# A graph network with edge lists: the slot columns rounded up to pairs instead of twenties

**Profile.** One profiled execution on the slowest core, in us unless ns is written; L12 is line 12 of the kernel. 1 busy time (PEld: TensorE's weight loads), 2 busy tenths in 40 slices (PEclk: granted clock), 3 DMA queues, 4 the chain that ended last, 5 costly groups with the idle time before them and its releaser, 6 DMA issues. The chain is left out here.

```text
span 6561.1 us, 95168 instructions
## 1 busy us (share of the span) xinstructions
PE 5051.6 (77%) x22209; PEld 3790.9 (58%) x22209; DVE 3822.5 (58%) x14518; ACT 2745.4 (42%) x8472; POOL 3840.1 (59%) x3897
## 2 busy tenths in 40 slices
PE   2368883997788429993888688857689997899798
PEld 0146662665566317772666466646456665899576
DVE  8557775234666561114888588861467745899422
ACT  0025654222444302222887488831311134899311
POOL 3777775775777657605777477746667720677000
PEclk9777885999878559996999799968889988555699
DMA  3013340101433325543444444431144420001000
GB/s 113 10 44 106 106 103 19 11 11 31 155 105 106 63 72 170 179 164 94 106 105 105 75 105 106 106 46 56 47 122 131 132 57 6 8 8 8 17 13 20
DMA packets 328600, 498.57 MB, mean 76 GB/s; under 512 B 111182, under 2 KB 232840, under 8 KB 328152
## 3 DMA queue, kind: packets, MB, share of 16 engines
q0 software_dynamic: 162112, 325.26, 20.7%
q1 hardware_dynamic: 157256, 153.67, 7.5%
q10 hardware_dynamic: 8784, 14.76, 0.6%
HBM read 421.78 MB, written 71.61 MB: 75 GB/s over the span
## 5 line engine op out<-in xcount | busy, mean ns | idle before, releaser
L985 PE MATMUL e_psO<-e_ROWS,e_S 128*128 128x257 f32 (+3 forms) x4080 | 1266.2, 438 | 4.7 <-DVE e_ROWS L1067 4.0
L890 POOL DMA_INDIRECT e_ROWS<-table,dst_other x880 | 845.4, 961 | 277.2 <-issue 230.6
L890 POOL DMA_INDIRECT e_ROWS<-table,src_other x840 | 816.8, 972 | 276.0 <-issue 235.4
L985 PEld LDWEIGHTS e_psO<-e_ROWS,e_S 128*128 128x128 f32 x4080 | 828.5, 236 | 77.1 <-DVE e_ROWS L1067 7.1
L942 ACT ACTIVATE e_VAL<-e_S,e_FAR 128x128 f32<-128x128 f32 x2160 | 696.2, 390 | 237.6 <-DVE e_FAR L1144 221.8
L1016 PE MATMUL e_psS<-ident,e_S 128*128 128x128 f32 x2040 | 510.2, 339 | 186.7 <-DVE e_S L1156 181.6
L900 ACT ACTIVATE e_ST<-e_psS 128x256 f32<-128x256 f32 x1020 | 388.1, 380 | 388.1 <-PE e_psS L1016 385.6
L1719 DVE SCALAR_TENSOR_TENSOR X<-m_psB,gates,X 128x256 f32 x275 | 133.1, 484 | 685.3 <-PE m_psB L1680 670.9
L1016 PEld LDWEIGHTS e_psS<-ident,e_S 128*128 128x128 f32 x2040 | 280.1, 168 | 424.6 <-DVE e_S L1156 377.7
L1000 PEld LDWEIGHTS e_psZ<-e_NB,e_ST 128*128 128x128 f32 x2400 | 392.1, 233 | 206.4 <-issue 202.1
L177 POOL DMA_INDIRECT dst_table<-dst_rec,dst_row x391 | 389.4, 996 | 176.6 <-issue 118.0
(11 more groups left out here) (526 smaller groups left out, 10542.7 us busy)
## 6 DMA issues: line engine op xcount, KB each, us to landing
m_W<-in_mW SPq DMA_DIRECT2D x64, 1024.0 KB, 5.4
e_ROWS<-table,src_other POOLq DMA_INDIRECT x1260, 2.8
e_ROWS<-table,dst_other POOLq DMA_INDIRECT x880, 2.8
src_table<-os_fill ACTq DMA_DIRECT2D x20, 672.0 KB
e_FE<-src_table SPq DMA_DIRECT2D x210, 64.0 KB
m_XR<-rows SPq DMA_DIRECT2D x32, 256.0 KB
results<-m_Y SPq DMA_DIRECT2D x32, 256.0 KB, 2.2
rows<-e_zeros SPq DMA_DIRECT2D x12, 640.0 KB
```

Of the source, the lines that this page charges most:

```text
L890: pool.indirect_dma_start(out=ROWS[:, v, i, :], out_offset=None, in_=table, in_offset=bass.IndirectOffsetOnAxis(ap=other[:, c:c + 1], axis ...
L985: ins = pe.matmul(psO[:, v % 2, i % each, 0:tw], S[:, v, i, :], ROWS[:, v, i, :], start=(shared or i == 0), stop=(shared or i == G - 1))
```

**Timings so far.**

| what | value |
|---|---|
| median of 3 runs | 6561.86 us (6556.58 to 6562.43) |
| the profiled execution's own time | 6562.92 us |
| its span | 6561.1 us |
| mean granted clock of TensorE | 0.833 |
| busy: PE, DVE, ACT, POOL | 77%, 58%, 42%, 59% |
| gathers of e0 and e2, and of e6 | 840 and 420 |
| gathers of the two dst passes, and of the router pass | 880 and 320 |

**Task.**

```python
# L0 and L1, for each head
h = x @ Wh
e = jnp.exp(-leaky_relu(alpha_src[src] + alpha_dst[dst]))
rowsum = segment_sum(e, src)
hp = segment_sum(e[:, None] * h[dst], src)
# L2, twice, and the router (heads = 4) with a softmax over the edges of dst
ex = jnp.exp(e - segment_max(e, dst)[dst])
out = segment_sum(hp[src] * (ex / denom[dst])[:, None], dst)
# L3
msg = x_j_all[idx_j] * (f_ij @ G.T)
summed = segment_sum(msg, idx_i)
```

**Patch.**

`columns_of` rounds the number of columns up to a multiple of G = 2 where it rounded up to a multiple of U * G = 20. With 50,000 edges and 25 tiles the src list (size 128) comes to 416 columns where it had 420, and the dst list (size 256) stays at 440; with 32,768 router edges 304 replace 320. The loops over groups now run over `n_grp` groups instead of whole rounds of ten. The padding of a table is written in 8 DMAs instead of 20, from a fill tile of 52, 55 or 38 columns where it had 21, 22 or 16. Each layer's arithmetic stays.

```diff
+FILLS = 8
@@ def columns_of(edges, size):
     most = (edges + NT * (size - 1)) // size * (size // P)
-    return -(-most // (U * G)) * (U * G)
+    return -(-most // G) * G
@@ def place_edges
-    fill_cols = c_all // (U * G)
+    fill_cols = -(-c_all // FILLS)
...
-            for q in range(U * G):
-                act.dma_start(by_part[:, q * fill_cols:(q + 1) * fill_cols, :], fill[:]).then_inc(filled, 16)
+            for q in range(FILLS):
+                end = min(c_all, (q + 1) * fill_cols)
+                act.dma_start(by_part[:, q * fill_cols:end, :], fill[:, 0:end - q * fill_cols, :]).then_inc(filled, 16)
...
-            act.wait_ge(filled, 1 + 16 * (U * G + (words is not None)))
+            act.wait_ge(filled, 1 + 16 * (FILLS + (words is not None)))
@@ def edge_pass, and edge_filter alike
-    n_loop = other.shape[1] // (U * G)
-    ahead = only_groups(n_loop * U)
+    n_grp = other.shape[1] // G
+    ahead = only_groups(n_grp)
...
-            for g in range(n_loop * U):
+            for g in range(n_grp):
...
-            for it in range(n_loop):
-                for j in range(U):
-                    body(it, j)
+            for g in range(n_grp):
+                body(g // U, g % U)
@@ def edge_filter, SyncE
-            with sp.Fori(0, n_loop - 1) as it:
+            with sp.Fori(0, n_grp // U - 1) as it:
                 for j in range(U):
                     load(it, j + U)
+            for g in range(n_grp // U * U, n_grp):
+                load(g // U, g % U)
```

More of the change, by code:

```diff
@@ L1199, in _ @@
                 dve.wait_ge(cleared, 1 + 1)
[L1200 to L1203, removed]
+            for g in range(n_grp):
+                tiles = tile_ids(nc, mybir.EngineType.DVE, tile_of, g * each, each)
+                body(g // U, g % U, tiles if shared else tiles[0])
             for v in range(U):
                 for i in range(G):
-                    dve.wait_ge(gathered[v][i], 16 * n_loop)
+                    dve.wait_ge(gathered[v][i], 16 * len(range(v, n_grp, U)))
 def finish_attention(nc, k, tag, acc, na, hd, elus, guard, jobs=()):
@@ L2444, in _ @@
                 load(0, j)
-            with sp.Fori(0, n_loop - 1) as it:
+            with sp.Fori(0, n_grp // U - 1) as it:
                 for j in range(U):
                     load(it, j + U)
+            for g in range(n_grp // U * U, n_grp):
+                load(g // U, g % U)
             for v in range(U):
-                sp.wait_ge(attr_in[v], 1 + 16 * n_loop)
+                sp.wait_ge(attr_in[v], 1 + 16 * len(range(v, n_grp, U)))
         @block.gpsimd
         def _(pool):
-            for g in range(n_loop * U):
+            for g in range(n_grp):
                 v = g % U
@@ L2553, in _ @@
                 body(0, j, None)
-            for it in range(n_loop):
-                for j in range(U):
-                    body(it, j, tile_ids(nc, mybir.EngineType.DVE, tile_of, (it * U + j) * G, G))
+            for g in range(n_grp):
+                body(g // U, g % U, tile_ids(nc, mybir.EngineType.DVE, tile_of, g * G, G))
             for v in range(U):
                 for i in range(G):
-                    dve.wait_ge(gathered[v][i], 16 * n_loop)
+                    dve.wait_ge(gathered[v][i], 16 * len(range(v, n_grp, U)))
 def residual_blocks(nc, k, tag, acc, VT, r1, b1, r2, b2, jobs=()):
```

**Forecast.** Padding groups end each pass at its own pace: small-step chain in the router, one-row gathers in e0, e2, e6. 25.0 us plus 5.7, 6.7 and 5.0 make 42.4; 6561.9 less 42.4 is 6519.5, predicted 6520 us, between 6507 and 6533.

**After the run.** New time over old: 0.9935, so faster.

| | before | after |
|---|---|---|
| median | 6559.22 us (4 runs, 6552.11 to 6562.43) | 6515.47 us (4 runs, 6509.40 to 6519.63) |
| profiled execution, its own time | 6562.92 us | 6509.40 us |
| its span | 6561.1 us | 6507.5 us |

The ratio after / before is 0.9935 (95% interval 0.9923 to 0.9947): 43.8 us less by the medians (35 to 51).

What follows compares the result with a forecast made beforehand.

Steps and rivals of the forecast that it cites:

- Groups removed times the period of a group: In the four shortened passes, each group fewer ends the stage one group's period earlier, whatever engine sets it; 42.4 us in sum.
- Eight router groups at 3.13 us, 25.0 us: In the router pass, 8 of 160 groups go at 3.13 us each, bound by the chain of small steps; 25.0 us.
- Six src groups at 2.9, 3.3 and 2.5 us, 17.4 us: In e0, e2 and e6, two of 210 groups each go, at the pace near the ends; 5.7, 6.7 and 5.0 us.
- One row is what makes them dear: Near the ends of e0, e2, e6, padding gathers all of one row set the pace, DMA share 0.88 to 0.99.
- The fill brings nothing: Its 20 issues take 26.4 us, but VectorE works until 97.45 us; the memset, some 2 us longer, hides too.
- A slower e6 by the new pitch of the table: Record loads of e6 slow to 2.9 us a group, 208 groups add 83 us, giving 6603 us; slower had chance 0.02.
- Shifts between the passes: In the feed-forward layers that follow, the granted clock can shift by a few us either way, which sets the range.

**Why the prediction was right, and where its size was off.**

The main cause: the change takes whole groups of padding off the ends of four passes, and each pass, a stage of its own, ends that much earlier. The four passes are 43.4 us shorter in the trace, against 43.8 us between the medians (6559.22 to 6515.47 us). The prediction said 42.4 us and 6520 us. That the two agree within 1.4 us is in part luck: the interval of the measured gain is 35 to 51 us, and the two lists changed one at a time gained 24.2 us each, 48.4 in sum.

- **Groups removed times the period of a group.** Held. The router list of 304 columns alone gave 24.2 us by the medians and shortened only its own pass, by 26.1 us. The src list of 416 columns alone gave 24.2 us, 20.2 of it in the three src passes of the trace. With both widths put back, 6565.0 us against 6562.8: nothing.
- **Eight router groups at 3.13 us, 25.0 us.** Held, slightly low: 26.3 us in the full change. First to last addition shrank by 25.9 us in the kernel with that list alone; the pace is 3.10 us a group with 160 groups and with 152, and the run-in of 30 us does not change. The last twelve groups stand 2.4 us apart, but in the long and the short list alike, so none of that price was in what went. The prediction called the pass bound by its chain of small steps; the trace points to TensorE instead, which is busy in 99.5 of 100 us there, at a clock of 0.50, with ScalarE at 95.1. The price of 3.13 us came from the additions and did not rest on the reason, which no run tested. Between 5700 and 5800 us of the kernel before, busy time of PE, PEld, DVE, ACT and POOL:

```profile
5700.00:5800.00 100.00, 99.48 (x445) 90.21 (x444) 90.72 (x478) 95.12 (x350) 70.96 (x64) 0.50 0.09 8
```

- **Six src groups at 2.9, 3.3 and 2.5 us, 17.4 us.** This is the term that was mis-sized. That the gathers of one row set the pace at the ends is shown, but the price was read from windows of 10 us with 7, 6 and 8 additions, in which the gathers were only beginning to queue: in the kernel before those of e0 land after 2.8 us near 955 us, 4.7 near 967 and 9.4 at 981. With ten groups of padding more in each pass the pace settles at 24 additions in 40 us, 3.3 us a group, in e0 and e2 and also in e6, which the prediction priced lowest at 2.5. These thirty groups cost 110.2 us by the medians, 3.7 us each (3.2 to 4.0). Six groups at 3.3 to 3.7 us are 20 to 22 us where the prediction had 17.4. The full change shows 17.1 us in these passes and the src list alone 20.2, but the e2 of the kernel before is short, 548.9 us where two kernels with the same src list have 551.6 and 551.7: against the mean of the three kernels that keep 420 columns and one padding row it is 19.4 and 22.5 us. So the term was some 3 to 5 us too small. In a change of thirty groups, where the same rows forecast 87 us, it would have been 23.
- **One row is what makes them dear.** Shown, by padding that points to 128 rows instead of one: with 440 columns in the src list the kernel went from 6671.8 to 6616.2 us, the gathers at the end of e0 landed after 2.8 us instead of 12.7, and the DMA share fell from 1.00 to 0.36; thirty groups then cost 77.8 us, 2.6 each. The prediction left open which engine sets the period of a group. Where the rows differ it is GpSimd, which issues a gather every 1.25 us without a gap over 0.3 us, so 2.5 us a group; where they are one row it is the DMA, which needs 1.67 us for each. Even while the granted clock was 0.50 and the additions fell from 8 to 5 in 10 us, in e6 of one kernel, the gathers kept their pace.
- **The fill brings nothing.** Held: 8 pieces instead of 20 cut the issuing from 26.4 to 5.7 us, in a stage that VectorE ends at 97.4 us, and the next stage starts 0.08 us earlier. Alone with the loops it measured a ratio of 1.0003 (0.9994 to 1.0013). The memset of the fill tile, 2.86 us instead of 1.21, hides as foreseen.
- **A slower e6 by the new pitch of the table,** 106,496 bytes between partitions instead of 107,520, was the way to a slower kernel. It did not come. All but the end of e6, the windows with additions to acc by VectorE, before:

```profile
4784.50:5290.00 505.50, 164.07 (x390) 0.95 0.47 132
```

and after:

```profile
4759.10:5264.60 505.50, 166.48 (x394) 0.95 0.46 131
```

The Trainium skill, "DMA: Bandwidth & Descriptors", in the section "Latency and other measured facts", has copies at 164 GB/s with a pitch of 2 MiB between the rows of the partitions and at 103 with 4 or 8 MiB, against 214 where 4 KiB were added to the 4 MiB. The pitches here are far below that, the new one 13 times 8 KiB, and the trace shows no loss, 131 against 132 GB/s.

- **Shifts between the passes.** The stages between gave 10.2 us in the profiled execution, which is not told from noise: over eight kernels their sum lies between 4368.6 and 4382.1 us, and the 43.4 us of the passes already make up the 43.8 us between the medians.

What stays open: why many gathers of one row are slow inside the memory or the DMA engines. The runs tell the address apart from the number and the size of the gathers, no more. Nor does a run test what the router pass is bound by, or why GpSimd leaves 0.3 us between two gathers.

**What to carry to other kernels.**

A list that is rounded up for the convenience of a loop costs its extra rounds at the full period of the pipeline, in every pass that walks it; count the rounds and read the period from the stage, over many groups and not from a window of 10 us. A stage whose gathers are issued without a gap is bound by the engine that issues them, however busy the others look: in most of e6 TensorE shows 97% busy and GpSimd 76%, and yet GpSimd sets the pace. Point padding at many rows: with 440 columns that was worth 55.6 us, and with the 420 columns of the kernel before 23.2 us (11 to 32), half of what the whole change gave. It was not measured on top of the change. Fewer and larger fill DMAs save issue time only, which is nothing where another engine ends the stage.

**What the runs showed of the hardware.**

Gathers that read one row of DRAM 128 times, one gather after the other, keep the 16 DMA engines busy to 0.95 to 1.00 at 77 to 82 GB/s in e0, while gathers of different rows of the same 1,040 bytes move 106 GB/s at a share of 0.4. One is done every 1.67 us, and with a new one issued every 1.25 us they queue: near the end of a list with 440 columns a gather lands after 12.7 us in place of 2.8. GpSimd is busy for 0.95 us with each gather in both cases.

The Trainium skill, "DMA: Bandwidth & Descriptors", in the section "Anatomy of one DMA — SWDGE (gpsimd) path", puts a DMA issued from GpSimd at about 2.0 us plus its bytes over 436 GB/s. For 128 rows of 1,040 bytes that is an estimate of 2.3 us; the trace agrees within 0.5 us where the rows differ (2.8 us) and is 10 us above it where they are one row.
